# Reordering GpSimd's products and norms around the turn of a sequence, and moving one state's dA from shared memory into a PSUM bank

**Profiler page.** How to read it: one execution, slowest core, us unless ns; L and a number is a source line. 1 busy time by engine, 2 the same in 40 slices (tenths; PEclk the granted TensorE clock), 3 DMA queues, 4 the chain that set the end, 5 groups by cost and what they waited for, 6 DMA issues and landing times. The chain is left out here.

```text
span 807.9 us, 9307 instructions
## 1 busy us (share of the span) xinstructions
PE 577.5 (71%) x2903; PEld 441.9 (55%) x2903; DVE 718.8 (89%) x1025; ACT 525.3 (65%) x1158; POOL 563.5 (70%) x380
## 2 busy tenths in 40 slices
PE   2657778787776768587787677785887858666555
PEld 1344556565554647465565556574756647555443
DVE  6342989999999999999999999999999998999742
ACT  3454867677776676867767766768677666764442
POOL 3341769686868777777868687777787786877532
PEclk9868888889898979899898979798989889887675
DMA  3004241524141413332332414233333224430000
GB/s 82 0 7 142 77 163 55 162 75 143 60 157 52 161 63 107 116 107 105 92 94 76 148 53 150 74 107 110 107 104 114 65 80 131 151 101 18 7 13 13
DMA packets 30093, 73.54 MB, mean 91 GB/s; under 512 B 3324, under 2 KB 13661, under 8 KB 30045
## 3 DMA queue, kind: packets, MB, share of 16 engines
q1 hardware_dynamic: 29056, 72.53, 28.0%
q10 hardware_dynamic: 988, 0.43, 0.2%
HBM read 70.33 MB, written 2.62 MB: 90 GB/s over the span
## 5 line engine op out<-in xcount | busy, mean ns | idle before, releaser
L358 POOL TENSOR_TENSOR hC<-hs,BC 128x1024 f32<-128x1024 f32 x128 | 359.8, 2811 | 30.5 <-DVE hs L670 29.2
L670 DVE TENSOR_TENSOR_SCAN hs<-dA_ps,dBx 128x512 f32<-128x512 f32 x176 | 211.2, 1207 | 5.8 <-ACT dA_ps L440 5.6
L440 ACT ACTIVATE dA_ps<-dt,negA 128x255 f32<-128x255 f32 x352 | 151.9, 467 | 56.7 <-DVE hs L670 56.4
L833 PE MATMUL y_ps<-ident,hC 128*128 128x128 f32 x1024 | 144.6, 288 | 17.0 <-POOL hC L358 16.7
L650 DVE TENSOR_TENSOR dBx<-BC,dtx_ps 128x1024 f32<-128x1024 f32 x128 | 152.7, 1193 | 0.0
L833 PEld LDWEIGHTS y_ps<-ident,hC 128*128 128x128 f32 x1024 | 125.8, 150 | 31.7 <-POOL hC L358 22.4
L670 DVE TENSOR_TENSOR_SCAN hs<-dA_sb,dBx 128x512 f32<-128x512 f32 x80 | 110.0, 1407 | 0.0
L847 PE MATMUL f_ps<-wguT,xqT 128*128 128x352 f32 x64 | 35.7, 649 | 63.0 <-ACT xc L497 63.0
L350 POOL TENSOR_TENSOR x_xn<-x_q,x_sc 128x256 f32<-128x256 f32 (+1 forms) x22 | 18.1, 821 | 84.3 <-DVE x_q L591 82.5
L854 PE MATMUL f_ps<-ident,h_xn 128*128 128x128 f32 (+1 forms) x128 | 24.4, 301 | 65.6 <-ACT hqT L475 51.4
L875 PE MATMUL a_ps<-nT,inT 128*128 128x256 f32 x256 | 70.5, 437 | 0.0
(11 more groups left out here) (144 smaller groups left out, 1193.8 us busy)
## 6 DMA issues: line engine op xcount, KB each, us to landing
BC<-bc_rows SPq DMA_DIRECT2D x64, 1024.0 KB, 6.1
fx<-in_L_attn_x_dram SPq DMA_DIRECT2D x16, 128.0 KB, 2.1
out_dram<-yo SPq DMA_DIRECT2D x16, 128.0 KB, 1.9
bc_rows<-bc SPq DMA_DIRECT2D x16, 32.0 KB, 1.5
in_raw<-in_L_attn_in_proj_w_dram ACTq DMA_DIRECT2D x1, 256.0 KB
sg<-in_L_ffn_w_down_dram SPq DMA_DIRECT2D x1, 176.0 KB, 3.2
sg<-in_L_ffn_w_gate_dram SPq DMA_DIRECT2D x2, 64.0 KB, 3.4
op_raw<-n_L_attn_out_proj_w_dram ACTq DMA_DIRECT2D x1, 128.0 KB
```

Of the source, the lines that this page charges most:

```text
L358: nc.gpsimd.tensor_tensor(hC[b][:], hs[b][:], C.unsqueeze(2).to_broadcast([P, CN, NH, L]), ALU.mult).then_inc(S["hC_ok"], 1)
L440: last = nc.scalar.activation(dst[:, hh, 1:L], dt[p][:, hh, 1:L], ACT.Exp, scale=negA[:, hh, s:s + 1])
L670: nc.vector.tensor_tensor_scan(hs[s][:, j].rearrange(flat), dA.rearrange(flat), dBx[c % 2][:, j].rearrange(flat), 0.0, ALU.mult, ALU.add). ...
L833: last = nc.tensor.matmul(y_ps[:, t, hh * P:(hh + 1) * P], hC[c % RING][:, j, hh, t * P:(t + 1) * P], ident[:], is_transpose=True, start=F ...
```

**Starting point.**

- device time, median of 3: 810.62 us
- profiled execution: its time, its span: 809.93 us, 807.9 us
- busy: VectorE (DVE): 718.8 us, 89%
- busy: TensorE matmul (PE): 577.5 us, 71%
- busy: GpSimd (POOL): 563.5 us, 70%
- busy: ScalarE (ACT): 525.3 us, 65%
- one full iteration, from one dt\*x (457.29) to the next (501.73): 44.44 us
- busy DVE in the stretch 467 to 512 us: 44.66 of 45.00 us
- second rounding step over h (L591), full tile: 1.59 us

**Reference program.**

```python
x = x + 0.5 * ffn(layernorm(x));  x = x + mamba(layernorm(x));  x = x + 0.5 * ffn(layernorm(x))

def mamba(x):
    xi, z = split(x @ in_proj_w.T)
    xc = silu(causal_conv4(xi) + conv_b)
    xp = xc @ x_proj_w.T                    # dt_raw, B (16), C (16)
    dt = softplus(dt_raw @ dt_proj_w.T + dt_proj_b)
    dA = exp(dt * A);  dBx = dt * xc * B    # 256 channels x 16 states
    h_t = dA_t * h_(t-1) + dBx_t;  y_t = sum over states of h_t * C_t
    return ((y + xc * D) * silu(z)) @ out_proj_w.T

def ffn(x):
    h = silu(fp4(x) @ fp4(w_gate).T) * (fp4(x) @ fp4(w_up).T)
    return fp4(h) @ fp4(w_down).T
def fp4(x):   # per block of 16: scale = max(max|x| / 6, 1e-12), round x / scale to the E2M1 grid, times scale
```

**Modification.** GpSimd makes hC of chunk 6 before the p norm (was after), and h's second scaling before hC of chunk 7 (was after). VectorE takes f's statistics directly behind dt\*x (was between h's two rounding steps). State (1, 1) leaves AHEAD_STATES: its dA is written into a PSUM bank, between (1, 0) and (3, 1) in the turn of the two banks, so the states behind it stand one place further on; the bank states are 12 instead of 11.

```diff
-    AHEAD_STATES = [(1, 1), (2, 0), (2, 1), (3, 0), (4, 0)]
+    AHEAD_STATES = [(2, 0), (2, 1), (3, 0), (4, 0)]
...
# GpSimd, iteration: for c in range(NC)
-                    if c == 7 and k.norm:
-                        layer_norm(p_mv, p_rstd, p_shift, 0, TS, "p", norms(i))
+                    if c == 0 and k.end:
+                        a, b = k.end
+                        by_block(h_xn[:, a:b], h_q[:, a:b], h_sc[:, a:b], (b - a) * HB, "h_round", feeds(i - 3), "h_quant")
...
                     if k.has_chunk(c - 1):
                         hC_chunk(k, c - 1)
-                    if c == 0 and k.end:
-                        a, b = k.end
-                        by_block(h_xn[:, a:b], h_q[:, a:b], h_sc[:, a:b], (b - a) * HB, "h_round", feeds(i - 3), "h_quant")
...
+                    if c == 7 and k.norm:
+                        layer_norm(p_mv, p_rstd, p_shift, 0, TS, "p", norms(i))
                     if c == 7 and k.start:
                         layer_norm(f_mv, f_rstd, f_shift, *k.start, "f", feeds(i))
...
# ScalarE, iteration
                 dA(k, 1, 0)
                 dA_ahead(k, 3, 0)
                 dA_ahead(k, 4, 0)
+                dA(k, 1, 1)
                 dA(k, 3, 1)
                 dA(k, 4, 1)
...
                 dA(k, NC, 0)
-                dA_ahead(k, NC + 1, 1)
                 dA_ahead(k, NC + 2, 0)
...
# VectorE, iteration, behind dt*x
-                scan_state(k, 7, 0)
-                dBx_chunk(k, 8)
-                if k.body:
-                    add_big(h_xn[:, ba:bb], h_m[:, ba:bb], h_q[:, ba:bb], "h", BF)
                 if k.start:
...
                     stats(fx[n], f_bn, f_mv, sa, sb, "f", feeds(i))
+                scan_state(k, 7, 0)
+                dBx_chunk(k, 8)
                 if k.body:
+                    add_big(h_xn[:, ba:bb], h_m[:, ba:bb], h_q[:, ba:bb], "h", BF)
                     take_big(h_m[:, ba:bb], h_q[:, ba:bb], "h", BF)
                 scan_state(k, 7, 1)
```

**Estimate beforehand.** The ScalarE loop from dt*x over zs to dt was to bound full iterations, at 44.9 us against 44.44; ten of them give +5 us, six half-tile ones perhaps nothing: 815 us, range 800 to 828.

**Effect.** The kernel now needs 1.4% more time.

The kernel after takes 821.03 us (median of 4 runs, 820.49 to 821.45), the kernel before 809.8 us beside it. The ratio is 1.0138, with a 95% interval of 1.0119 to 1.0157: 11.2 us slower. In the profiled executions the span went from 807.9 to 819.1 us, the same 11.2 us.

What follows compares the result with a forecast made beforehand.

Steps and rivals of the forecast that it cites:

- VectorE's saving: VectorE in full iterations: 2.5 us less work, at h's first rounding step (0.75), x_inv (1.4) and one scan (1.5 to 1.2).
- The later start of z: ScalarE in full iterations: dA waits for a scan sharing its bank, so zs starts 18.6 us after dt*x, before 17.0.
- The waits in which the saving ends: VectorE in full iterations: its 2.5 us less work turn into waits for sp_lost and dt.
- The chain from zs to dt: ScalarE and TensorE, full iterations: 26.2 us from zs to dt's end, making the ScalarE loop 44.9 us against 44.44.
- The iterations with half tiles: The six iterations with half tiles, whose slack is no larger, add perhaps nothing to the time.
- The other side: Chain behind z catches up its later start; VectorE's gain shows by 1 us an iteration: 796 us; faster had 0.34.

**Why the prediction was right in its direction and too small in its size.**

The forecast was 815 us, 4.4 us above the kernel before; the change cost 11.2 us.

**The main cause.** With (1, 1) in the turn of the two PSUM banks, dA of (4, 1) gets the bank that scan (1, 1) reads, and ScalarE, which works in program order, has z's SiLU directly behind it. In full iterations zs started 18.63 us after dt\*x instead of 17.01, and the loop zs, gate and up, softplus, dt, next dt\*x, which had about 1 us to spare, set the pace: the next dt\*x started 0.10 us behind dt's end in all eight full iterations. Three runs show it, beside 810.11 us for the kernel before. The new order without the bank took 782.91 us; the bank without the new order took 854.82 us; both together, but with dA of (4, 1) moved behind the gate and up stage so that nothing ahead of zs waits for the scan, took 788.03 us. The whole change took 821.03 us. That the wait counts, and not only the pair of activations ahead of zs, is seen from the kernel with the bank alone: ScalarE has the same instructions in the same order as after the whole change, scan (1, 1) ends 2.50 us later after dt\*x (18.91 against 16.41), and zs starts 2.50 us later (21.13 against 18.63). Of the 2.21 us that zs lost against the kernel with dA of (4, 1) moved (16.42), 1.34 are the wait and 0.87 the pair itself.

**VectorE's saving: right, the scans a little more than forecast.** The forecast was 2.5 us less work in a full iteration: 0.75 at the first rounding step over h, 1.4 at x_inv, 0.3 at scan (1, 1). Measured: 2.37 to 1.62 us, 1.64 to 0.17 us, and scans (1, 1) and (2, 0) together 3.09 to 2.37 us. With the new order alone six of the eight full iterations, in which VectorE did not wait for dt, took 42.1 to 42.4 us instead of 44.4 to 44.7. x_inv is the clearest sign of what the order bought: in the kernel before it ended at 474.29, with GpSimd's hC, which ended at 474.26. The Trainium skill (SBUF — State Buffer, "Who interferes with whom") says that a VectorE tensor_scalar in a two-port mode and a GpSimd instruction exclude each other, and that the one that begins first holds the shared ports for the whole of its length. The trace agrees: hC had begun 0.75 us before x_inv, which took 1.64 us; after the change hC ended 0.06 us behind x_inv's start, and x_inv took 0.17 us. In which mode x_inv ran no row shows.

**The later start of z: right in full iterations.** The forecast was 18.6 us after dt\*x; the trace has 18.62 or 18.63 in seven of the eight full iterations, and 18.45 in the first. It rested on scan (1, 1) ending 16.4 us after dt\*x; it ended at 16.41.

**The waits in which the saving ends: right in place.** The forecast was that VectorE's saving turns into waits for dt and for the input of sp_lost, its step inside softplus. The waits for sp_lost's input went from 2.4 to 25.4 us, those for dt from 5.9 to 23.2 us.

**The chain from zs to dt: mis-sized, 26.2 us in the sum.** It measured 25.9 to 27.5 us over eight full iterations, 26.65 on average (26.29 before), so that an iteration takes 45.36 us instead of the 44.9 of the forecast, against 44.50 before: 0.86 us more in each where 0.46 had been forecast. The sum had ten such iterations; the traces have eight, so they cost 6.9 us and not 5. Most of the chain's excess lies in TensorE's clock in two of the eight. Three stretches of the kernel after are gate and up of one iteration (343.57 to 352.40), the down matmuls of that iteration (363.76 to 367.50) and the down matmuls of the next one (408.29 to 412.98). Each line has the stretch, its length, the busy time of PE, PEld, DVE, ACT and POOL, and then the granted clock (1.00 is the full one), DMA's share and GB/s:

```profile
343.57:352.40 8.83, 6.02 (x17) 3.91 (x18) 8.83 (x9) 5.23 (x12) 7.49 (x3) 0.62 0.01 2
```

```profile
363.76:367.50 3.74, 3.74 (x36) 3.71 (x35) 3.74 (x9) 1.57 (x5) 3.67 (x3) 1.00 0.27 107
```

```profile
408.29:412.98 4.69, 4.69 (x30) 4.65 (x29) 3.54 (x8) 1.56 (x4) 4.62 (x3) 0.64 0.20 80
```

and the down matmuls of these two iterations in TensorE's timeline:

```profile
362.50 0.64 PE L853 MATMUL f_ps<-ident,h_xn 128*96 128x128 f32 x4 [2.71 <-ACT hqT L475]
...
363.85 2.91 PE L945 MATMUL f_ps<-wdT,hqT 128*128 128x128 f32 x24
```

```profile
407.02 0.64 PE L853 MATMUL f_ps<-ident,h_xn 128*96 128x128 f32 x4 [2.72 <-ACT hqT L475]
...
408.45 4.42 PE L945 MATMUL f_ps<-wdT,hqT 128*128 128x128 f32 x24
```

The same 24 matmuls take 1.5 us longer where the granted clock is mostly at its lower level, 1.2 instead of 2.4 GHz. In the kernel before, this stage ended 3.0 us after ScalarE's copy of the last piece of h in all eight full iterations; after, two of the eight take 4.6, which is 3.2 us of the 3.6 by which the eight chains exceed eight times 26.2. It does not come of z's later start: with the new order alone, where zs starts 16.25 us after dt\*x on average, two of the eight take 4.6 as well, and with the bank alone, where zs starts latest, none does. In full iterations the slow stage was seen only in kernels with the new order, in half-tile ones also in the kernel before; why was not settled.

Gate and up run partly at the lower level in both kernels. The groups of their first matmuls, in the kernel before and in the one with the whole change but dA of (4, 1) moved:

```profile
L847 PE MATMUL f_ps<-wguT,xqT 128*128 128x352 f32 x64 | 35.7, 649 | 63.0 <-ACT xc L497 63.0
```

```profile
L845 PE MATMUL f_ps<-wguT,xqT 128*128 128x352 f32 x64 | 39.4, 713 | 62.3 <-ACT xc L497 62.3
```

After the whole change TensorE waits 99.0 us for xc ahead of them, and one matmul takes 714 ns on average. But the kernel with dA of (4, 1) moved has 713 ns behind 62.3 us of waiting, as much as the kernel before, so the longer wait alone does not explain the slower matmuls. The Trainium skill (TensorE: Matmul & The Clock Gate, "What's actually happening") has TensorE's clock fall to half after idleness; by that rule idle time ahead of a stage would cost twice, once as a wait and once as a slow start. The trace agrees as far as the lower level stands behind the 2.72 us wait ahead of the slow down matmuls; but the fast ones of the iteration before have the same wait (2.71 us) and keep the full clock, so which wait brings the lower level was not settled here.

**The iterations with half tiles: the step that failed.** The forecast gave them "perhaps nothing", with the remark that their slack is no larger. The remark was right, and it speaks against the nothing. Seven intervals between two dt\*x are not full ones, four ahead of the eight and three behind. In four of the seven dt\*x started 0.1 us behind dt's end already in the kernel before, so that a later z had no slack to go into. z's start moved by 1.4 to 2.7 us in them, in five of the seven by more than the 1.6 us of the full ones. ScalarE normalizes half a tile there (0.86 us instead of 1.63) and reached zs earlier in the kernel before, 15.78 us after dt\*x in the iteration from 590.60:

```profile
606.38 0.60 ACT L493 ACTIVATE zs<-f_ps 128x512 f32<-128x512 f32 x1
```

After the change zs is tied to the scan wherever that lies, 18.46 us after dt\*x in the iteration from 598.90:

```profile
615.18 0.87 ACT L440 ACTIVATE dA_ps<-dt,negA 128x255 f32<-128x255 f32 x2 [1.89 <-DVE hs L670]
...
617.36 0.60 ACT L494 ACTIVATE zs<-f_ps 128x512 f32<-128x512 f32 x1
```

The four intervals ahead of the full ones took 154.72 us before and take 159.83: 5.1 us more. The last three took 42.77, 43.23 and 37.31 us and take 44.80, 43.54 and 39.67: 4.7 us more. Together the half-tile iterations lose 9.8 us, more than the eight full ones (6.9). The sum closes with what lies outside: the first dt\*x starts 3.7 us earlier (76.23 instead of 79.89; with the new order alone it is 2.9 us earlier too), and 1.8 us less lie behind the last one. 5.1 + 6.9 + 4.7 - 3.7 - 1.8 is 11.2 us.

**The other side did not come.** The forecast had a way to a faster kernel, 796 us, by which the chain catches up the later z and the kernel gains about 1 us an iteration. It did not: the chain took 26.65 us instead of 26.29. ScalarE worked from z's SiLU to softplus without a wait for VectorE, only for TensorE's results, and VectorE's step inside softplus, sp_lost, was itself waiting for ScalarE.

**What to carry to other kernels.**

When a tile moves from a buffer of its own into a ring of two, look at whom its neighbours in the ring now wait for, and at what stands behind them in the program order of that engine: here 0.7 us less on two scans bought a wait of 1.34 us, and 0.87 us of work with it, ahead of the head of another engine's chain, and 38 us went with it (821.03 against 782.91). The saturated engine is not the only loop: write down when its inputs are ready and when it takes them, for every kind of iteration. A loop with 1 us to spare did not take over in six of eight full iterations when VectorE's got 2.3 us shorter by the new order alone, since z started 0.8 us earlier too and the chain behind it was 0.7 us shorter on average; it did when z started 1.6 us later. A pair of activations that nobody needs soon belongs behind the head of the chain, where its engine waits anyway: that brought 33 of the 38 us back, and the tile of its own was still the faster one by 5 us.

**What the runs showed of the hardware that had not been expected.**

The effects of the two parts do not add up: -27.2 us for the order and +44.7 us for the bank would give +17.5, and together they gave +11.2. A short instruction held up beside GpSimd costs what its engine loses, 1.5 us, while it is off the other loop; with a scan behind it that the other loop waits for, it lengthens that one too (zs at 21.13 us in the kernel with the bank alone, 18.63 with the order added).

The same instructions from zs to dt took between 24.1 us (in the kernel with the new order alone) and 27.5 us (in the kernel after), depending on the iteration. TensorE's granted clock is part of it. In the kernel with the new order alone gate and up of one iteration (375.20 to 381.20) ran at a granted 1.00, against 0.62 in the kernel after, and dt landed 24.05 us behind zs there. In the iteration of the kernel after whose gate and up had 0.62 it was 25.93 us, and 27.38 in the next one, whose down matmuls were slow too. The stretch at 1.00, and the first of its gate and up matmuls in TensorE's timeline:

```profile
375.20:381.20 6.00, 5.38 (x28) 3.99 (x28) 6.00 (x6) 4.28 (x11) 4.84 (x3) 1.00 0.01 3
```

```profile
375.82 0.83 PE L846 MATMUL f_ps<-wguT,xqT 128*128 128x352 f32 x2 [1.88 <-ACT xc L497]
```

TensorE had waited 1.88 us ahead of them, and 6.21 us ahead of those at 0.62. A chain through TensorE is thus no fixed number: an estimate of it from one trace, as the 26.2 us here, carries an error of more than the 1 us that decided this case.
